# Lane numbers made by VectorE and source rows converted by ScalarE, in the opening of a graph layer

## The diff under test

VectorE makes the two lane arrays, from the step numbers, directly in bf16, in place of an iota, a copy and a multiplication on GpSimd. The array `lanes32` goes. ScalarE converts the source rows to float, between its copies of the transposed destinations and those of the sources; before, GpSimd did it. The counts of the constants' semaphore follow: its last value is 4 in place of 5, and a new semaphore `s_lanes` says that the lane arrays are made.

```diff
-        lanes32 = carve(SUB * LANE)
...
-            pool.iota(lanes32, [[1, SUB], [0, LANE]], base=0, channel_multiplier=0,
-                      allow_small_or_imprecise_dtypes=True).then_inc(s_issue, 1)
-            pool.wait_ge(s_issue, 4)
-            pool.tensor_copy(r_by_lane, lanes32)
-            pool.tensor_scalar(q_by_lane, lanes32[:, 0:WIN * LANE], float(SUB), None, ALU.mult).then_inc(s_const, 1)
             pool.memset(mean_of, 1.0 / D).then_inc(s_const, 1)
-            pool.wait_ge(s_src, 16 * 3)
-            pool.tensor_copy(src_rows[0:PAIRS, :], src_rows_i[0:PAIRS, :]).then_inc(s_srcf, 1)
...
             for e in range(2):
+                if e == 1:
+                    act.wait_ge(s_src, 16 * 3)
+                    act.activation(src_rows[0:PAIRS, :], src_rows_i[0:PAIRS, :], ACT.Copy).then_inc(s_srcf, 1)
                 for b in range(PAIR // 4):
...
-            pe.wait_ge(s_const, 5)
+            pe.wait_ge(s_const, 4)
...
             dve.memset(epscol[:, :], EPS)
+            dve.wait_ge(s_const, 3)
+
+            def lanes(n):
+                return bc(steps32[:, 0:n].rearrange("p (n c) -> p n c", c=1), [P, n, LANE])
+
+            dve.tensor_copy(r_by_lane.rearrange("p (n c) -> p n c", c=LANE), lanes(SUB))
+            dve.tensor_scalar(q_by_lane.rearrange("p (n c) -> p n c", c=LANE), lanes(WIN), float(SUB), None, ALU.mult)\
+               .then_inc(s_lanes, 1)
             dve.wait_ge(s_mean, 1)
...
-            dve.wait_ge(s_const, 5)
+            dve.wait_ge(s_lanes, 1)
```

More of the change, by code:

```diff
@@ L242, in gps_layer_kernel @@
         s_const = sem("constants_made")
+        s_lanes = sem("lane_numbers_made")
         s_masks = sem("partition_masks_made")
```

## The program it belongs to

```python
def gcn_conv(x, W, b, src, dst, num_nodes):
    h = x @ W
    s = jnp.concatenate([src, loop])
    d = jnp.concatenate([dst, loop])
    deg = jax.ops.segment_sum(jnp.ones_like(d), d, num_segments=num_nodes)
    dinv = jnp.where(deg > 0, jax.lax.rsqrt(deg), 0.0)
    msg = h[s] * (dinv[s] * dinv[d])[:, None]
    return jax.ops.segment_sum(msg, d, num_segments=num_nodes) + b
...
edge_index = jnp.stack([src, dst])
xn = _layernorm(x, axis=-1)
x = x + gnn(xn, W1, b1, W2, b2, edge_index) + mix(xn)
x = x + ffn(_layernorm(x, axis=-1))
```

## Baseline

| what | us |
|---|---|
| median of 3 runs (lowest, highest) | 5224.47 (5221.44, 5228.19) |
| the profiled execution's time, its span | 5221.83, 5220.1 |
| GpSimd busy | 3186.0, of which gather issues 3166.5 |
| TensorE busy | 2693.6 |
| VectorE busy | 1674.5 |
| ScalarE busy | 1184.1 |

### Its profile

The page is one execution under the profiler, slowest core; times in us unless marked ns, Lnnn a source line. Parts: engine busy times, 40 slices in busy tenths (PEclk is TensorE's granted clock), DMA queues, the critical chain, the costliest instruction groups (busy, mean ns, idle before and its releaser), DMA issues.

```text
span 5220.1 us, 59699 instructions
## 1 busy us (share of the span) xinstructions
PE 2693.6 (52%) x16362; PEld 2387.1 (46%) x16363; DVE 1674.5 (32%) x4543; ACT 1184.1 (23%) x2573; POOL 3186.0 (61%) x3400
## 2 busy tenths in 40 slices
PE   6444334334434334334346656656666665665663
PEld 6433333333333333333235655645555555555552
DVE  6222322322322322323223333323333333332336
ACT  2311111111111111111013323323323332322331
POOL 0466666666666666666566666666666666666650
PEclk9766666666666666666668878888888888888886
DMA  4211111111111111111211111111111111111116
GB/s 133 72 48 49 48 48 49 47 48 49 48 48 49 48 47 50 47 48 49 61 47 50 49 48 49 49 48 49 50 49 50 49 50 48 50 49 47 50 45 200
DMA packets 191388, 288.72 MB, mean 55 GB/s; under 512 B 59612, under 2 KB 137604, under 8 KB 191110
## 3 DMA queue, kind: packets, MB, share of 16 engines
q0 software_dynamic: 106496, 218.32, 16.6%
q1 hardware_dynamic: 83588, 68.55, 4.2%
q10 hardware_dynamic: 1232, 1.05, 0.1%
HBM read 249.19 MB, written 38.49 MB: 55 GB/s over the span
## 4 chain that ended last, share of the span: by engine, by line
another core or an unknown queue 38%; PE 23%; issue 15%; DVE 9%; ACT 9%; DVEq 5%; DMA 0%; ACTq 0%; POOL 0%; SPq 0%; POOLq 0%
PE bank L869 9%; PE bank L734 6%; PE bank L854 3%; ACT arena L608 3%; ACT L597 2%; PE bank L852 2%; DVEq L346 1%; DVE acc L1160 1%; ACT gW L597 1%; DVE arena L1227 1%; DVEq L1160 1%; ACT arena L600 1%; ACT arena L578 1%; PE bank L770 1%
## 5 line engine op out<-in xcount | busy, mean ns | idle before, releaser
L498 POOL DMA_INDIRECT arena<-table,idx_now x3328 | 3166.5, 951 | 1870.3 <-issue 942.6
L734 PE MATMUL bank<-arena 128*128 128x128 f32 x6656 | 1176.2, 325 | 154.0 <-DVE arena L1149 97.4
L734 PEld LDWEIGHTS bank<-arena 128*128 128x128 f32 x6656 | 1114.8, 242 | 193.9 <-DVE arena L1149 73.3
L1160 DVE SCALAR_TENSOR_TENSOR acc<-bank,from_base,acc 128x128 f32 x416 | 145.7, 350 | 2964.5 <-remote 2546.2
L770 PE MATMUL bank<-ident,arena 128*128 128x128 f32 x196 | 67.5, 448 | 1123.1 <-ACT arena L578 1097.5
L1149 DVE SCALAR_TENSOR_TENSOR arena<-dst_of,base_col,bank 128x1024 f32 (+1 forms) x416 | 532.4, 1280 | 109.8 <-DVE acc L1160 74.6
L770 PEld LDWEIGHTS bank<-ident,arena 128*128 128x128 f32 x196 | 28.3, 203 | 1141.9 <-ACT arena L578 1115.5
L878 PE MATMUL bank<-arena 128*128 128x256 f32 x1568 | 400.9, 401 | 175.0 <-ACT arena L608 174.7
L869 PE MATMUL bank<-arena 128*128 128x128 f32 x3136 | 406.0, 284 | 75.7 <-ACT arena L604 37.9
L869 PEld LDWEIGHTS bank<-arena 128*128 128x128 f32 x3136 | 378.4, 197 | 95.3 <-issue 50.2
L878 PEld LDWEIGHTS bank<-arena 128*128 128x128 f32 x1568 | 295.5, 199 | 226.7 <-ACT arena L608 191.8
(11 more groups left out here) (251 smaller groups left out, 2710.6 us busy)
## 6 DMA issues: line engine op xcount, KB each, us to landing
arena<-table,idx_now POOLq DMA_INDIRECT x3328
base_rows<-arena SPq DMA_DIRECT2D x98, 128.0 KB
xs<-in_x_dram SPq DMA_DIRECT2D x6, 1792.0 KB, 17.1
acc<-base_rows SPq DMA_DIRECT2D x9, 896.0 KB, 9.8
out_dram<-acc SPq DMA_DIRECT2D x8, 896.0 KB, 7.8
table<-acc SPq DMA_DIRECT2D x98, 64.0 KB
table<-acc SPq DMA_DIRECT2D x6, 896.0 KB, 4.6
arena<-base_rows SPq DMA_DIRECT2D x5, 896.0 KB, 11.7
```

The source lines that it names most:

```text
L498: pool.indirect_dma_start(ring[:, quarter * HALF + k, :], None, table[layer], bass.IndirectOffsetOnAxis(ap=idx_now[:, gg % 2, c:c + 1], ax ...
L734: last = nc.tensor.matmul(visit_sum[h][:, 0:F], S[:, h, k, :], ring[:, quarter * HALF + k, :], start=(k == 0), stop=(k == HALF - 1))
L1160: last = dve.scalar_tensor_tensor(a, visit_sum[h][:, 0:F], mask[:, ds(turn, 1)], a, ALU.mult, ALU.add)
```

## Forecast, written ahead of the run

The prediction took the two gather passes as unchanged and only the opening's chain to the one-hots as shortened: 5224.5 us less 1.6 us gives 5222.9, forecast as 5223 us, range 5214 to 5230.

## On the chip

About level: a run takes 0.2% more time than it did.

| | before | after |
|---|---|---|
| median of 30 runs each | 5224.47 us | 5234.99 us |
| lowest and highest | 5219.48, 5228.19 | 5226.74, 5239.50 |
| profiled execution, its span | 5221.83, 5220.1 us | 5235.26, 5233.5 us |
| mean granted TensorE clock | 0.753 | 0.747 |

The ratio after to before is 1.002, 95% interval 1.0015 to 1.0026. The kernel became slower by about 10.5 us, outside the predicted range.

What follows compares the result with a forecast made beforehand.

Steps and rivals of the forecast that it cites:

- the rest is two passes of gathers, whose work the change leaves as it is: After the first 28 us of a 5,220 us span: gather issues, TensorE's sums and VectorE's additions keep their work.
- The opening: First 28 us of the span, where four pieces move; a gain of 1.6 us was forecast.
- The two lane instructions: On VectorE from about 4.2 us: the pair estimated at 0.5 us, hidden in VectorE's idle time.
- ScalarE's conversion: Source rows on ScalarE: at most 2.6 us, started at 19.2 and done by 21.8 us, just in time.
- The 1x104 shift: VectorE's shift on the chain to the one-hots: 1.78 us before, against 202 ns for a later one.
- the transposes: They read the converted source rows in the opening; their start was to move from 23.50 to 21.9 us.
- The stall of the shift: VectorE's 1x104 shift, while GpSimd's conversion ran: 1.58 us of stall, which the change removes.
- The rival for a slower end: Long loops: shifted code makes each of 208 pair visits wait 0.05 us more, 10.4 us, giving 5235 us; slower chance 0.08.
- The chance of 0.08 for a slower end: Whole kernel: chance 0.08 of slower by over 0.2%, beside 0.83 within 0.2% and 0.09 faster.

## Afterwards

### Why the prediction was wrong

The kernel was forecast at 5223 us and took 5234.99. **The main cause:** the iota, the copy and the multiplication that left GpSimd. In a program without the three, one gather issue of the first pass takes 944 ns and not 951, and the third of every four pairs takes 23.1 us and not 22.8 (a pair is a row of 2,048 edges, for which GpSimd issues 16 gathers). This made the first pass 8.5 of the 10.5 us longer (2393.15 to 2401.65). Put back on GpSimd with results that nobody reads, the three instructions took the kernel from 5192.0 to 5182.5 us on one chip, where the kernel before took 5179.4; three fills of the same memory in their places left it at 5194.75. That the shorter issue is what makes the pair longer is not shown: the two went together in ten profiles.

- **The step that failed: "the rest is two passes of gathers, whose work the change leaves as it is".** No instruction of the passes was changed, yet in the first pass their commonest one changed its duration by 0.7%, and the pass its length. The prediction took unchanged code for unchanged time. Also, the sign could not be read from the issue: 16 shorter issues gain about 0.1 us in a pair, but before each pair GpSimd waits for TensorE's sums of an earlier one, and that wait grew by about 0.2 us per pair (294.7 to 314.5 us of idle time in some 95 pairs), more than half of it behind the third pair of four (2.96 to 3.45 us).
- **The opening was right.** The two lane instructions end 0.28 us after they start, where 0.5 was allowed, and hide in VectorE's idle time. ScalarE's conversion took 1.91 us against an estimate of at most 2.6. The 1x104 shift fell from 1.78 to 0.20 us, and the transposes began at 21.96 us where 21.9 was forecast. The first gather came 2.65 us earlier, 1.6 of it forecast. Over the ten profiles the first gather came at 176.3 to 178.7 us where ScalarE converts and at 178.9 to 180.2 where GpSimd does.
- **The stall of the shift was read rightly.** The prediction took 1.58 of the 1.78 us of VectorE's 1x104 shift for a stall behind GpSimd's conversion of the source rows. With the lane numbers moved and the conversion left on GpSimd, the shift took 0.20 us and the instruction behind it 1.94: in both traces the first 1x104 instruction that starts after the 1.9 us conversion is held to its end. With the conversion alone moved neither is held, and the kernel took 5221.39 us, ratio 0.9997 (0.9988 to 1.0006). The Trainium skill says in "SBUF — State Buffer", section "SBUF: two separate sides", that VectorE and GpSimd share a pair of ports, and that the one that starts first keeps it for its whole instruction; on VectorE's side this holds for an instruction in a two-port mode or with two inputs from SBUF, and no run here shows whether the 1x104 rows are such. By that rule a row held so would end with the conversion; the trace of before agrees, as both ended within 0.1 us of each other.
- **The rival for a slower end had the right time, 5235 us, by luck, and the wrong mechanism.** It had each of 208 pair visits wait 0.05 us more because the loops' code moves; no row stood behind the 0.05. With VectorE's new instructions added to the kernel before, and nothing taken from GpSimd, the ratio was 1.0007 (0.9998 to 1.0016). With three fills on GpSimd in place of its three instructions, so that their number and waits stay, the loss stayed (1.0031, 1.0019 to 1.0043). So the kind of the instructions counts, and their number or place does not suffice. And the loss is not even: 0.4 us in one pair of four, nearly nothing in the others. The chance of 0.08 for a slower end was small for a span in which 3,328 issues of one kind follow each other.
- **What the prediction could have read.** The first pass of before has pairs of distinct lengths: by their place in the set of four for which GpSimd copies its indices at once, they average 22.8, 23.1, 22.8 and 23.6 us. Here one place went from one of these lengths to another, and its 26 pairs together took 9.0 us more.

Three things stay open. First, why the third pair becomes long, and whether the shorter issue makes it so or only goes with it. Second, which of the three instructions counts: another iota and the conversion from int32 to f32 remained on GpSimd in a kernel of 944 ns, which leaves the copy to bf16 and the multiplication by a constant the likelier ones. Third, the second pass, which was 5.3 us longer in the profile of after, but on the other chips showed no difference that stands out from its own spread (2463.0 to 2466.8 us). On the first chip the twelfth of a pair's 16 issues took about 1.19 us in some 80 pairs of the second pass of after, where it began mostly 0.05 us behind a VectorE multiplication of 0.42 us, and in no pair of before, where it began mostly 0.29 us behind it. That the long issues lengthen the second pass is not shown.

### What to carry to other kernels

A change in the start-up can alter a steady loop that it does not touch, so compare the duration of the loop's commonest instruction and the period of each kind of iteration before blaming anything that was moved. Do it stage by stage: over the whole span the means here were 951 and 949 ns, and only the first pass alone showed 951 and 944. A shorter issue is no faster kernel while a wait for another engine ends the iteration. To find what a removed instruction did, run it with a result that nobody reads, beside the changed kernel on the same chip.

### What the runs showed of the hardware that was not expected

- **The instructions that a program has for GpSimd change the time of its other instructions.** In the first pass the gather issue takes 951 ns in the five profiles whose program has the copy and the multiplication on GpSimd, and 944 ns in the five without them; the medians of both passes are 952 and 944 ns. Even rows that come before the exchanged instructions differ. GpSimd's groups by line and shape, 0 to 20 us, on the third chip, with the copy and the multiplication:

```profile
L473 POOL IOTA arena<- 128x392 f32 x1 | 0.5, 463 | 0.0
...
L462 POOL TENSOR_SCALAR_AFFINE_SELECT ident<-ident 128x128 f32<-128x128 f32 x1 | 0.3, 284 | 0.2 <-POOL ident L460 0.2
```

and with fills in their place:

```profile
L473 POOL IOTA arena<- 128x392 f32 x1 | 0.5, 458 | 0.0
...
L462 POOL TENSOR_SCALAR_AFFINE_SELECT ident<-ident 128x128 f32<-128x128 f32 x1 | 0.3, 288 | 0.2 <-POOL ident L460 0.2
```

  The ten profiles fall apart in the same way: this iota takes 462 or 463 ns in the five and 457 or 458 in the others, the selection 284 and 287 or 288. So the difference is there before the exchanged instructions run in that execution, and some rows are longer with them and some shorter. What in the program makes it is not shown.
- **The same kernel takes 5224 us on one chip and 5179 to 5181 on two others**, some 0.85% apart, four times the effect studied here. Only kernels of one chip were compared.
